# Modulation sums and attention bias moved to GpSimd, VectorE's norms cut into single steps

### What is the reference?

```
mod = (silu(c) @ wmod).reshape(8, 6, 1, 1024)            # sa, ca, ga, sb, cb, gb
ga, gb = sign(.) * max(|.|, 0.25) of ga, gb
h = layernorm(x) * (1 + ca) + sa                          # x: (8, 2048, 1024)
Q, K, V = h @ wq + bq, h @ wk + bk, h @ wv + bv
Q, K, V reshaped to (8*16, 2048, 64); ctx = softmax(Q K^T / 8) V, back to (8, 2048, 1024)
x = x + ga * (layernorm(ctx @ wo + bo + h) * gamma + beta)
h2 = layernorm(x) * (1 + cb) + sb
g = softmax(h2 @ gate_w + gate_b); g = g where g >= 0.1, made to sum to 1
x = x + gb * sum over 8 experts e of g[e] * (h2 @ ew[e] + eb[e])
```

### What was edited?

GpSimd makes the last 24 of the 48 modulation sums (CB, SB and GB), each as a scaling and an addition. The row bo + bv wo is spread once over the partitions by two matmuls (unit R) into the tile bob, and GpSimd adds bob to the h tiles 1 to 15, after these have been transposed; O units of these tiles lose their ninth matmul. VectorE's norm operations become single steps, each placed by a planner at build time between evictions, and ScalarE's small steps follow that plan. The M units of CB and GB change their stage. GpSimd takes rows, betas and biases in the order of their planned steps.

```diff
             if h == 2:
-                u += [("M", 3, 0), ("M", 3, 1)]
+                u = [("R", 0, 0), ("R", 0, 1)] + u
+            if h == 12:
...
+                u += [("M", 5, 0), ("M", 5, 1)]
         else:
             u += [("K", g, 2), ("K", g, 3)] + [("V", g, j) for j in range(4)]
             if h == 3:
+                u = [("M", 3, 0), ("M", 3, 1)] + u
...
-        u += [("G", 0, 0), ("M", 5, 0), ("M", 5, 1), ("O", 13, 0), ("O", 13, 1)]
+        u += [("G", 0, 0), ("O", 13, 0), ("O", 13, 1)]
...
-SIZE = {"T": (8, 1), "C": (8, 1), "Q": (16, 2), "K": (16, 2), "V": (8, 2), "O": (9, 2), "B": (8, 2), "M": (1, 1),
-        "E": (8, 2), "G": (NFC * GATED, 2)}
+SIZE = {"T": (8, 1), "C": (8, 1), "Q": (16, 2), "K": (16, 2), "V": (8, 2), "O": (8, 2), "B": (8, 2), "M": (1, 1),
+        "R": (1, 1), "E": (8, 2), "G": (NFC * GATED, 2)}
 BLOCKS = STEPS // 2
+def size_of(u):
+    return 9 if u[:2] == ("O", 0) else SIZE[u[0]][0]
...
-SUMS = ([(0, s) for s in (13, 15, 17, 27, 29, 31)] + [(1, s) for s in (4, 6, 26, 28, 30)]
-        + [(2, s) for s in (2, 7, 9, 11, 13, 18, 20, 22, 26, 28)] + [(3, s) for s in (7, 9, 13)]
-        + [(4, 17), (4, 24)] + [(h, 24) for h in range(5, 11)])
...
+def side_steps():
+    due = [0.0] * (NSTEP + 1)
+    for k in range(len(FIRST), len(ORDER)):
+        u = ORDER[k]
+        if u not in VALUES:
+            due[2 * ENDS[k] + 2] += EVICT[u[0]] + (1.0 if u[0] == "Q" and u[2] % 2 == 1 else 0.0)
+    for n in range(8, NSTEP, 8):
+        due[n] += 0.8
+    at, free = dict(HEAD0), 0.0
+    left = [(h, p) for h in range(NT) for p in SIDE[h]]
+    for n in range(NSTEP):
+        free = max(free, CLOCK[n]) + due[n]
+        nxt = next((m for m in range(n + 1, NSTEP) if due[m] > 0.0), NSTEP)
+        while left:
+            h, p = left[0]
+            soon = STEPS * h + (2 if p[0] == "pre_stat" else 0)
+            soon = max(soon, AFTER.get(p, 0))
+            if p[0] in LAG:
+                what, lag = LAG[p[0]]
+                soon = max(soon, at[what, p[1] | 1 if what == "stat" else p[1]] + lag)
+            if p[0] in ("clamp", "spread"):
+                soon = max(soon, 2 * ENDS[UNIT["M", 2, 1]] + 3)
+            if p[0] == "new_centre" and p[1] < 2:
+                soon = max(soon, 2 * ENDS[UNIT["M", 4, 1]] + 3)
+            if p[0] == "gate_max":
+                soon = max(soon, 2 * ENDS[UNIT["G", 0, 0]] + 3)
+            cost = COST.get(p[0], 1.35)
+            if n < soon or free + cost > CLOCK[nxt] + SLACK:
+                break
+            at[p] = n
+            free += cost
+            left.pop(0)
+    assert not left, left
+    return at
...
+SUMMED = AT["sum", 23] + 1
+POOLED = sorted([(SUMMED + 5 * (k - 24), "row", k) for k in range(24, 48)]
+                + [(AT["spread", 1] + 2, "beta", 0)] + [(STEPS * (t + 1) + 29, "beta", t) for t in range(1, 12)]
+                + [(2 * ENDS[UNIT["R", 0, 1]] + 4, "bias", 1)] + [(STEPS * (t + 1) + 1, "bias", t) for t in range(2, 13)])
...
+    def bias_row(q, t):
+        if t == 1:
+            q.wait_ge(sem["unit_free"], UNIT[("R", 0, 1)] + 1)
+            q.wait_ge(sem["unit_free"], UNIT[("T", 0, 1)] + 1)
+        if t in (2, 3):
+            q.wait_ge(sem["unit_free"], UNIT[("T", 1, 1)] + 1)
+        if t >= 4:
+            q.wait_ge(sem["hT_in"], 32 * (t // 2 - 1))
+        if t >= 2:
+            q.wait_ge(sem["exp_done"], STEPS * (t + 1))
+        q.tensor_tensor(hb[t % 6][:, :], hb[t % 6][:, :], bob[:, :], ALU.add
+                        ).then_inc(sem["hbo_done"])
+    def load_row(q, k):
+        if k < 40:
+            q.dma_start(MOD[k % 3][:, :], mod_rows(k)).then_inc(sem["gm_in%d" % (k % 3)], 16)
+        else:
+            q.dma_start(MOD[4 + k % 2][:, :], mod_rows(k)).then_inc(sem["gbm_in%d" % (k % 2)], 16)
+    def sum_row(q, k):
+        b, fc = k // 8, k % 8
+        acc = MOD[ACC[b]][:, :]
+        if b < 5:
+            stage = MOD[k % 3][:, :]
+            q.wait_ge(sem["gm_in%d" % (k % 3)], 16 * ((k - 16) // 3 + 1))
+        else:
+            stage = MOD[4 + k % 2][:, :]
+            q.wait_ge(sem["gbm_in%d" % (k % 2)], 16 * (k // 2 - 19))
+        if fc == 0:
+            if b == 5:
+                q.wait_ge(sem["unit_done"], UNIT[("M", 3, 1)] + 1)
+            q.tensor_scalar(acc, stage, s_col[:, fc:fc + 1], 0.0, ALU.mult, ALU.add
+                            ).then_inc(sem["row_step"])
+        else:
+            q.tensor_scalar(stage, stage, s_col[:, fc:fc + 1], 0.0, ALU.mult, ALU.add
+                            ).then_inc(sem["scaled"])
+            q.wait_ge(sem["scaled"], k - 24 - (k - 24) // 8)
+            q.tensor_tensor(acc, acc, stage, ALU.add).then_inc(sem["row_step"])
+        q.wait_ge(sem["row_step"], k - 23)
...
+        for _, what, k in POOLED:
+            if what == "row":
+                if k == 24:
+                    load_w(q, 3, wo_h)
+                    q.dma_start(bvcol[:, :], bv_h.ap().rearrange("a (f p) -> p (f a)", p=128),
+                                allow_slow_non_contiguous=True).then_inc(sem["bv_in"], 16)
+                if k == 32:
+                    q.dma_start(gw_bf[:, :].rearrange("p (f g) -> p f g", f=NFC),
+                                gw_h.ap().rearrange("(f p) g -> p f g", p=128)
+                                ).then_inc(sem["gw_in"], 16)
+                sum_row(q, k)
+                if k + 3 < 40:
+                    load_row(q, k + 3)
+                if k == 38:
+                    q.wait_ge(sem["gamga_done"], 1)
+                    load_row(q, 40)
+                    load_row(q, 41)
+                if 40 <= k < 46:
+                    load_row(q, k + 2)
+            if what == "beta":
+                x_and_beta(q, k)
+            if what == "bias":
+                bias_row(q, k)
...
         if kind == "M":
-            q.wait_ge(sem["acc_step"], 8 * (g + 1))
+            if g < 3:
+                q.wait_ge(sem["acc_step"], 8 * (g + 1))
+            else:
+                q.wait_ge(sem["row_step"], 8 * (g - 2))
...
+                mm = q.matmul(out, cols(ctx[g % 2], fc, 128),
+                              W[3][:, DM * fc + 512 * j:DM * fc + 512 * (j + 1)],
+                              start=(fc == 0), stop=(fc == NFC - 1 and g > 0))
+                if fc == NFC - 1 and g > 0:
+                    mm.then_inc(sem["unit_done"])
                 yield
-            q.matmul(out, sel[:, :], cols(borow, j, 512), start=False, stop=True
+            if g == 0:
+                q.matmul(out, sel[:, :], cols(borow, j, 512), start=False, stop=True
+                         ).then_inc(sem["unit_done"])
+                yield
+        if kind == "R":
...
+            q.tensor_copy(cols(bob, j, 512), ps).then_inc(sem["unit_free"])
         if kind == "O":
+            if g > 0:
+                q.wait_ge(sem["hbo_done"], g)
...
-    def chain_b(q, t):
+    def pre_centre(q, t):
+        centre(q, 2, pre[t % 2][:, :], GAMGA[:, :])
...
+            for what, t in (p for p in AT if AT[p] == n):
+                if what == "sum":
+                    accumulate(q, t)
+                if what == "stat":
+                    ln1_stats(q, t // 2, t % 2)
...
```

More of the change, by code:

```diff
@@ L107, in pace @@
         for u, w in zip(some, wide):
-            n = SIZE[u[0]][0]
+            n = size_of(u)
             for k in range(w):
@@ L116, with step_times @@
 QUOTA, ENDS = pace()
-SUMS = ([(0, s) for s in (13, 15, 17, 27, 29, 31)] + [(1, s) for s in (4, 6, 26, 28, 30)]
-        + [(2, s) for s in (2, 7, 9, 11, 13, 18, 20, 22, 26, 28)] + [(3, s) for s in (7, 9, 13)]
-        + [(4, 17), (4, 24)] + [(h, 24) for h in range(5, 11)])
+UNIT_US = {"T": 0.44, "C": 0.44, "Q": 1.74, "K": 1.74, "V": 1.73, "O": 1.73, "B": 1.73, "M": 1.05,
+           "R": 0.22, "E": 1.73, "G": 2.5}
+def step_times():
+    blocks = [1.15] * BLOCKS * NT
+    for k in range(len(FIRST), len(ORDER)):
+        u = ORDER[k]
+        first = ENDS[k - 1] + 1 if k > len(FIRST) else 0
+        for m in range(first, ENDS[k] + 1):
+            blocks[m] += UNIT_US[u[0]] / (ENDS[k] + 1 - first)
+    clock = [0.0]
+    for n in range(NSTEP + 8):
+        clock.append(clock[-1] + max(1.95, blocks[min(n // 2, BLOCKS * NT - 1)]) / 2)
+    return clock
@@ new lines @@
+CLOCK = step_times()
+SIDE = {
+    0: [],
+    1: [("stat", 4), ("stat", 5), ("centre", 4), ("scale", 4),
+        ("clamp", 0), ("spread", 0), ("centre", 5), ("scale", 5), ("clamp", 1), ("spread", 1)],
+    2: [("pre_stat", 0), ("pre_centre", 0), ("pre_scale", 0), ("new_stat", 0), ("stat", 6),
+        ("stat", 7)],
+    3: [("pre_stat", 1), ("centre", 6), ("scale", 6), ("pre_centre", 1), ("pre_scale", 1),
+        ("centre", 7), ("scale", 7), ("new_stat", 1), ("new_centre", 0), ("new_scale", 0),
+        ("new_centre", 1), ("new_scale", 1)],
+    14: [("pre_stat", 12), ("gate_max", 0), ("pre_centre", 12), ("pre_scale", 12),
+         ("gate_sum", 0), ("gate_keep", 0), ("gate_part", 0), ("new_stat", 12),
+         ("new_centre", 12), ("new_scale", 12)],
+}
```

(171 more changed lines are left out.)

23 lines of the change are left out of this document (6 added, 17 removed).

### What does the profiler show before the change?

One profiled execution on the slowest core, in us unless ns is written; L12 is line 12 of the kernel. 1 busy time (PEld: TensorE's weight loads), 2 busy tenths in 40 slices (PEclk: granted clock), 3 DMA queues, 4 the chain that ended last, 5 costly groups with the idle time before them and its releaser, 6 DMA issues.

```text
span 1081.4 us, 22515 instructions; the slowest of 8 cores (1074.6 to 1081.4 us)
## 1 busy us (share of the span) xinstructions
PE 1021.1 (94%) x9060; PEld 514.6 (48%) x9060; DVE 651.7 (60%) x829; ACT 519.0 (48%) x625; POOL 99.6 (9%) x137
## 2 busy tenths in 40 slices
PE   0889998899999999999998999999999999999998
PEld 0355645445555465555554444444444444444443
DVE  4645677656666667656446458435653334847976
ACT  1037977889999999999997960000000000000000
POOL 1200112100011110000111121011010100000000
PEclk9899999999999999999999999999999999999999
DMA  8996945453242522413366546554032222010033
GB/s 240 215 188 214 176 119 157 128 108 83 87 108 80 119 68 63 113 36 64 61 124 106 100 92 108 165 78 78 1 42 38 36 43 77 2 65 15 1 156 155
DMA packets 83192, 105.63 MB, mean 98 GB/s; under 512 B 51953, under 2 KB 56049, under 8 KB 83090
## 3 DMA queue, kind: packets, MB, share of 16 engines
q0 software_dynamic: 22272, 42.03, 21.6%
q1 hardware_dynamic: 57698, 62.15, 20.2%
q10 hardware_dynamic: 3120, 0.01, 0.2%
HBM read 101.90 MB, written 16.78 MB: 110 GB/s over the span
## 4 chain that ended last, share of the span: by engine, by line
PE 82%; DMA 7%; DVE 3%; DVEq 3%; issue 2%; ACT 1%; POOL 1%; ACTq 0%; SPq 0%; POOLq 0%
PE P L730 39%; PE P L668 12%; PE P L649 10%; PE P L575 9%; DMA wq_sb<-wq 4%; PE P L607 4%; PE P L586 4%; DMA mod<-wmod 2%; PE P L618 2%; ACT PT L505 1%; DVEq L912 1%; DVEq L895 1%; DVE mod L796 1%; PE P L611 1%; PE P L543 0%
## 5 line engine op out<-in xcount | busy, mean ns | idle before, releaser
L505 ACT ACTIVATE PT<-P 128x1024 bf16<-128x1024 f32 x512 | 492.1, 1024 | 100.2 <-PE P L651 88.7
L1095 DVE SCALAR_TENSOR_TENSOR facc<-P,wgate,facc 128x1024 bf16<-128x1024 f32 x88 | 112.9, 1283 | 139.0 <-PE P L730 137.6
L668 PEld LDWEIGHTS P<-Vt,PT 128*128 128x128 bf16 x4096 | 139.8, 98 | 118.2 <-issue 117.9
L668 PE MATMUL P<-Vt,PT 128*128 128x65 bf16 x4096 | 170.3, 194 | 9.2 <-DVE ct L896 8.6
L730 PE MATMUL P<-wv_sb,h2T 128*128 128x512 bf16 x512 | 112.1, 379 | 0.0
L730 PE MATMUL P<-wk_sb,h2T 128*128 128x512 bf16 x512 | 111.3, 379 | 0.0
L730 PE MATMUL P<-wo_sb,h2T 128*128 128x512 bf16 x512 | 110.8, 379 | 0.0
L730 PE MATMUL P<-wq_sb,h2T 128*128 128x512 bf16 x432 | 94.2, 379 | 0.0
L649 PE MATMUL P<-Qn,Kt 64*128 64x512 bf16 x256 | 82.4, 383 | 3.5 <-DVE Qx L867 1.9
L649 PE MATMUL P<-Qx,Kt 64*128 64x512 bf16 x256 | 82.2, 381 | 0.7 <-ACT PT L505 0.6
L651 PE MATMUL P<-Qx,Kt 64*128 64x512 bf16 x256 | 82.5, 383 | 0.0
(11 more groups left out here) (145 smaller groups left out, 918.8 us busy)
## 6 DMA issues: line engine op xcount, KB each, us to landing
mod<-wmod POOLq DMA_DIRECT2D x32, 512.0 KB, 4.8
xin<-x SPq DMA_DIRECT2D x16, 512.0 KB, 5.4
mod<-wmod SPq DMA_DIRECT2D x16, 512.0 KB, 9.9
xr<-x SPq DMA_DIRECT2D x16, 512.0 KB, 4.1
xnew<-xr SPq DMA_DIRECT2D x16, 512.0 KB, 2.6
wq_sb<-ew POOLq DMA_DIRECT2D x16, 256.0 KB, 6.1
wk_sb<-ew POOLq DMA_DIRECT2D x16, 256.0 KB, 5.9
wv_sb<-ew POOLq DMA_DIRECT2D x16, 256.0 KB, 6.7
```

The source lines that it names most:

```text
L505: q.activation(PT[n % 4][:, :], S[n % 3][:, :], AF.Exp, bias=-3.0, scale=0.125).then_inc(sem["exp_done"])
L668: mm = q.matmul(pv3[:, b, :], cols(PT[n % 4], 4 * i + b, 128), v4[:, h % 4, 2 * p + i, :], start=(p == 0 and i == 0 and b == 0), stop=(p = ...
L1095: q.scalar_tensor_tensor(acc, ps[:, :], w, acc, ALU.mult, ALU.add).then_inc(sem["job_free"])
```

### How fast was the old version?

| | |
|---|---|
| median of 3 runs | 1086.33 us (1084.91 to 1086.69) |
| profiled execution, span of its slowest core | 1081.4 us (the cores: 1074.6 to 1081.4) |
| TensorE busy | 1021.1 us, 94% |
| VectorE busy | 651.7 us, 60% |
| ScalarE busy | 519.0 us, 48% |
| GpSimd busy | 99.6 us, 9% |
| chain that ended last, by engine | PE 82%, DMA 7%, DVE 3%, DVEq 3%, issue 2% |

### What did the forecast say?

In the attention stage TensorE's own work was taken to bound, exponentials close behind, VectorE only through late evictions. 1086 - 6 (matmuls, net) - 5 (TensorE's waits) = 1075 us, 8 times in 10 between 1064 and 1086.

### What happened to the run time?

New time over old: 1.0148, so slower.

The changed kernel takes 1101.52 us (median of 4 runs, 1099.63 to 1102.77) against 1086.33 us before: 1.0148 times as long, 95% interval 1.013 to 1.0165. It is slower by 15 to 16 us; 1075 us was forecast. One more run of the kernel before, 1248.82 us, fell into a slower state of the chip, and it and such runs of the experiments are left out of all medians here.

What follows compares the result with a forecast made beforehand.

Steps and rivals of the forecast that it cites:

- off the path: 24 sums on GpSimd, 107 us, beside 15 bias additions of at most 34 us; no time charged if GpSimd keeps up.
- the 4.5 us for a row: On GpSimd, a sum's scaling and addition, the addition 2.237 us; the plan gives a row 5.7 us.
- The strongest way to slower: GpSimd falls behind at 7.5 us a row; a spreading matmul or late eviction holds TensorE about 20 us: 1100 us.
- Saved matmuls: On TensorE, 28 bias matmuls fewer, about 7 us; new bias-row matmuls and narrow room take back about 1: net 6 us.
- fewer late evictions of VectorE: Sums taken off VectorE and singly placed norm steps save 5 of TensorE's 11.9 us of waits for context chunks and Qn.

### Why was the prediction wrong?

**The main cause.** The kernel became slower because the 24 modulation sums on GpSimd keep VectorE from working, and VectorE empties the PSUM banks that TensorE waits for. With the sums cut to 8 of 1024 columns and all else of the change kept, the kernel takes 1076.2 us instead of 1101.5 us (1086.3 us before the change). With GpSimd nearly as busy as after the change (203.5 against 213.8 us) and each row handed over at the same step, but by sums replaced with operations that write and don't read, and with VectorE's SBUF copies left out, it takes 1074.7 us. So neither GpSimd's work nor its lateness costs the 25 us; the waits of VectorE do.

**The step that failed.** The prediction put the sums on GpSimd "off the path", at no cost as long as GpSimd kept its pace. It kept it: an addition took 2.52 us and a scaling 1.17 us, together below the 4.5 us for a row that were reckoned with. The term put at nothing measured 25 us: part of VectorE's work stands still meanwhile. Copies within SBUF, which take 0.42 us, took up to 3.71 us, and norm steps with two SBUF tensors, 1.28 us, over 3 us. In the median of the cores, VectorE's instructions became longer by 11.9 us in copies and 21.3 us in norm steps, more in all than the 29 us of sums that it was relieved of. Of the norm steps' part 6.9 us remain with sums and biases both cut to 8 columns: they belong to steps that the new order put beside GpSimd's beta additions, which the kernel before had too.

The Trainium skill states this in "SBUF — State Buffer", section "Who interferes with whom": a VectorE operation with two SBUF inputs contends with a GpSimd operation that reads SBUF, not with one that only writes, and a copy in a two-port mode contends with GpSimd; the later of the two waits for the whole instruction. By that rule most of VectorE's norm steps and its copies within SBUF were exposed. The runs agree on both kinds: with memsets, which only write, in place of the sums the norm step xr<-u is at 1284 ns, as undisturbed, and the first of each two copies still waits, 1117 ns in the mean instead of 421. They differ in one point: a copy waited not for one GpSimd instruction but through two (3.71 us across 2.13 and 1.11 us).

A sign of it stood in the trace before. The norm steps of one shape all took 1284 ns, but the group that met the old beta addition once had a longer mean (groups of the kernel before, DVE from 60 to 640 us):

```profile
L908 DVE SCALAR_TENSOR_TENSOR u<-pre,mv,GAMGA 128x1024 f32<-128x1024 bf16 x14 | 19.4, 1383 | 1.3
L908 DVE SCALAR_TENSOR_TENSOR u<-xin,mv,CAb 128x1024 f32<-128x1024 f32 x14 | 18.0, 1284 | 1.3
```

Fourteen operations with 99 ns more in the mean are 1.4 us more in all: one operation of 2.67 us beside a GpSimd addition. The 16 additions on GpSimd met such a step once; with 24 sums and 15 biases more such meetings became frequent.

**How the waits became time.** TensorE's waits in the early attention grew: on the slowest cores it was idle for 9 us of the 62 us from 184 us on and for 9.5 us of the next 62 us, against 6.2 and 2.4 us before. Part of this came by way of ScalarE, whose small norm steps waited 13.7 us for VectorE's statistics between 90 and 320 us, against 2.2 us before and 2.6 us with the short sums, and held up the evictions and exponentials behind them. Behind these waits the granted clock fell: 22.2 us of the attention ran at 1.2 GHz, against 8.5 us before and 3.4 us with the short sums. At half the speed, these 13.7 us more of the lower clock are worth some 7 us of the loss, by estimate. The fourth and fifth attention stages, 39.1 and 36.1 us long before, took 45.0 and 43.8 us.

**The strongest way to slower, as told.** About 1100 us was named for the case that GpSimd falls behind and TensorE or an eviction waits for its sums or biases. The time came out so, the mechanism did not: in the trace after, no operation of VectorE, ScalarE or TensorE waits for GpSimd's semaphores between 60 and 660 us on any core, and with GpSimd equally late but write-only, and the copies left out, the kernel took 1074.7 us. That the number of this path came out is luck.

**The gains that were forecast.** Saved matmuls were reckoned at 6 us and fewer late evictions of VectorE at 5 us, 11 in all. About as much came: with the sums on 8 columns the change is worth 9 us (ratio 0.9913), and with the sums write-only and the copies left out 12 us (0.9891; the copies' own work is missing there too). How these split between the matmuls, the relief of VectorE and the new order was not measured, so each term stays unconfirmed. (28 matmuls fell away, as reckoned; of 30 in the trace before, two stay, and one of the 28 lies just behind the attention.) The new order has a price of its own in the later even stages, 34.2 us against 32.8, where a norm step now meets the beta addition (seen in the trace, not taken apart by a run). Where the sum of GB over the partitions moved from stage 14 to stage 12, stage 12 grew from 32.8 to 37.0 us and stage 14 fell from 39.0 to 33.2, along with the other changes there.

### What carries over to other kernels?

Before work goes from VectorE to GpSimd, look at what VectorE does at that time. In this kernel its operations that read PSUM, and its statistics on one SBUF tensor, kept their lengths beside GpSimd; operations with two SBUF tensors and copies within SBUF did not. Count these two kinds in the stage, and take the length of a GpSimd operation, or of several in a row, as the possible wait of each that meets one. Such a wait shows as a longer instruction and not as idle time, so look in the trace before for groups of one shape whose means differ: the longer one may have met GpSimd. To test such a wait, make the GpSimd side short (against two-input operations write-only is enough), or take the VectorE operation out; shortening the VectorE operation left the wait as it was.

### What was not expected of the hardware?

- A waiting copy waited through two GpSimd operations: 3.71 us through an addition of 2.13 us and a scaling of 1.11 us that followed each other.
- The wait did not shrink with the one that waits: a copy of 16 elements, 0.17 us alone, stood for up to 3.57 us.
- GpSimd's addition of two bf16 tiles took nearly as long as that of two f32 tiles, 2.12 against 2.22 us for 128 x 1024.
